# Attention units with two float32 blocks, q and k copied out of PSUM, and a turned selection made by comparing spread slot numbers

**Profiler page.** The page is one execution under the profiler, slowest core; times in us unless marked ns, Lnnn a source line. Parts: engine busy times, 40 slices in busy tenths (PEclk is TensorE's granted clock), DMA queues, the critical chain, the costliest instruction groups (busy, mean ns, idle before and its releaser), DMA issues. The chain is left out here.

```text
span 449.0 us, 8222 instructions
## 1 busy us (share of the span) xinstructions
PE 406.6 (91%) x2666; PEld 342.0 (76%) x2666; DVE 329.6 (73%) x730; ACT 264.0 (59%) x503; POOL 160.7 (36%) x131
## 2 busy tenths in 40 slices
PE   0988988799999999999979999999998895889995
PEld 0567756677888888888868888888887684678793
DVE  2566544879898999989968998998987637883333
ACT  2155627557667767767756676676666246756431
POOL 6720122345534644644635355356354001000000
PEclk9999999999999999999999999999999997699999
DMA  8300000075000000000000000000000000000001
GB/s 231 123 1 0 3 0 1 0 203 219 2 1 1 1 1 2 1 1 1 2 4 1 0 1 0 1 0 1 0 1 0 2 1 0 1 1 1 1 1 48
DMA packets 7509, 9.67 MB, mean 22 GB/s; under 512 B 371, under 2 KB 4270, under 8 KB 7470
## 3 DMA queue, kind: packets, MB, share of 16 engines
q1 hardware_dynamic: 5646, 7.11, 5.2%
q10 hardware_dynamic: 1824, 2.10, 1.6%
HBM read 8.68 MB, written 0.52 MB: 21 GB/s over the span
## 5 line engine op out<-in xcount | busy, mean ns | idle before, releaser
L1423 PEld LDWEIGHTS pair<-v_s,probs_T 128*128 128x128 f32 x1024 | 132.8, 191 | 8.0 <-ACT probs_T L648 0.7
L1423 PE MATMUL pair<-v_s,probs_T 128*128 128x129 f32 x1024 | 134.9, 275 | 0.2 <-ACT probs_T L648 0.2
L648 ACT ACTIVATE probs_T<-bank 128x512 f32<-128x512 f32 x128 | 72.7, 593 | 74.6 <-PE bank L1411 74.5
L968 DVE TENSOR_REDUCE negmax<-pair 128x1 f32<-128x512 f32 x128 | 88.1, 688 | 16.0 <-PE pair L1392 14.1
L475 POOL TENSOR_TENSOR q_s<-kq,k_s 64x512 fp32r<-64x512 f32 x29 | 37.1, 1278 | 114.3 <-DVE k_s L947 114.2
L465 POOL TENSOR_TENSOR qk_rstd<-qk_ms,minus_half 128x8 f32<-128x8 f32 x32 | 56.7, 1773 | 21.2 <-DVE qk_ms L932 18.3
L1392 PE MATMUL pair<-k_s,q_s 128*128 128x512 f32 x128 | 57.7, 451 | 5.4 <-DVE negmax L968 3.4
L1406 PE MATMUL bank<-q_s,k_s 128*128 128x512 f32 x128 | 55.7, 435 | 0.0
L1411 PE MATMUL bank<-q_shift,k_low 128*128 128x512 f32 x128 | 50.6, 395 | 1.4 <-DVE q_shift L975 0.7
L475 POOL TENSOR_TENSOR k_low<-kq,k_s 64x512 fp32r<-64x512 f32 x29 | 37.1, 1279 | 2.2
L988 DVE SCALAR_TENSOR_TENSOR x_att<-pair,o_rec,x_att 128x128 f32<-128x128 f32 x128 | 36.1, 344 | 1.9
(11 more groups left out here) (279 smaller groups left out, 694.2 us busy)
## 6 DMA issues: line engine op xcount, KB each, us to landing
fc_raw<-in_L_cond_fc2s_dram SPq DMA_DIRECT2D x1, 2048.0 KB, 15.0
x_in<-in_x_dram ACTq DMA_DIRECT2D x1, 512.0 KB, 4.2
w<-in_L_cond_mlp_w_dram SPq DMA_DIRECT2D x2, 256.0 KB, 3.3
wout<-in_L_cond_Wout_dram SPq DMA_DIRECT2D x1, 512.0 KB
b_all<-in_L_cond_b2s_dram SPq DMA_DIRECT2D x1, 512.0 KB, 11.6
out_dram<-final SPq DMA_DIRECT2D x2, 256.0 KB, 3.4
film<-in_L_cond_film_w_dram SPq DMA_DIRECT2D x2, 128.0 KB, 5.7
wq<-in_L_cond_q_w_dram SPq DMA_DIRECT2D x1, 64.0 KB, 7.4
```

The source lines that it names most:

```text
L648: act.activation(probs_T[:, k % 2, :], bank[2 + k % 2][:, :], ACT.Exp).then_inc(exp_done, 1)
L968: dve.tensor_reduce(negmax[:, c:c + 1], bank[0][:, :], AX, ALU.max, negate=True).then_inc(max_done, 1)
L1423: last = pe.matmul(pair4[:, c // 2, c % 2 * (D + 1):(c % 2 + 1) * (D + 1)], probs_T[:, k % 2, c * P:c * P + P], v_s[:, r % (2 * PAIRS), k, :],
```

**Starting point.**

| what | value |
|---|---|
| median of 3 runs | 450.45 us |
| the profiled execution: its time, its span | 450.74 us, 449.0 us |
| TensorE (PE) busy, of the span | 406.6 us (91%) |
| VectorE (DVE) busy | 329.6 us (73%) |
| ScalarE (ACT) busy | 264.0 us (59%) |
| GpSimd (POOL) busy | 160.7 us (36%) |
| 120 to 200 us (attention): PE, DVE, ACT, POOL busy | 79.88, 72.03, 55.02, 41.73 us |
| 390 to 410 us (selection, gather): PE, DVE, ACT busy | 18.05, 17.10, 11.66 us |

**Computes.**

```python
b, n, d = x.shape
shift = jax.nn.silu(t) @ W_ada.T + b_ada
h = _ln(x, ln1_g, ln1_b) + shift
qkv = (h @ Wqkv.T).reshape(b, n, 3, H, HD)
q = _ln(qkv[:, :, 0].transpose(0, 2, 1, 3), qn_g, qn_b)
k = _ln(qkv[:, :, 1].transpose(0, 2, 1, 3), kn_g, kn_b)
v = qkv[:, :, 2].transpose(0, 2, 1, 3)
scores = jnp.einsum('bhnd,bhmd->bhnm', q, k) / jnp.sqrt(jnp.float32(HD))
attn = jax.nn.softmax(scores, axis=-1)
o = jnp.einsum('bhnm,bhmd->bhnd', attn, v)
o = o.transpose(0, 2, 1, 3).reshape(b, n, H * HD)
x = x + o @ Wout.T
tok = x.reshape(-1, d)
gate = jax.nn.softmax(tok @ Wgate.T, axis=-1)
k_cap = bs // E
vals, idx = jax.lax.top_k(gate.T, k_cap)
idx_flat = idx.T.reshape(-1)
w = vals.T
g = _ln(tok[idx_flat], mlp_g, mlp_b).reshape(k_cap, E, d)
y = jnp.einsum('ked,ehd->keh', g, fc1s) + b1s
y = jax.nn.gelu(y, approximate=True)
y = jnp.einsum('keh,edh->ked', y, fc2s) + b2s
y = y * w[..., None]
tok = tok.at[idx_flat].add(y.reshape(-1, d))
```

**Patch.** In a unit, the order of TensorE's work becomes: scores 0, transposed scores 0 and 1, scores 1, project, scores 2, transposed scores 2, turn, mix 0, mix 1, scores 3, transposed scores 3, mix 2, the transpose of the maxima, mix 3. ScalarE copies q and k out of PSUM (`piece_copy`), puts v in its place at once, and takes the copy of k's high part from VectorE. GpSimd makes the mean's addition, with the division by HD moved into the affine columns. In the expert stage the transposes of the one-hot selection go; instead a product of the slot numbers with the identity spreads each expert's slot numbers over all partitions, and a comparison with the partition's number (on VectorE for experts 0 to 3, in two steps on ScalarE for 4 to 7) gives the turned selection.

```diff
@@ GpSimd
-            def piece_scale(p, lows_before):
-                wait(pool, ss_done, p + 1)
-                wait(pool, normed, p)
+            def piece_scale(p, p_in, lows_before):
+                wait(pool, sq_summed, p + 1)
                 wait(pool, lows_done, 2 * lows_before)
-                pool.tensor_tensor(qk_rstd[:, :, :].rearrange("p c t -> p (c t)"),
+                wait(pool, rstd_done, p)
+                wait(pool, normed, p - 1)
+                pool.tensor_tensor(qk_ms[:, :, :].rearrange("p c t -> p (c t)"),
+                                   qk_ss[:, :, :].rearrange("p c t -> p (c t)"),
+                                   head_eps[:, :], ALU.add).then_inc(mean_ready, 1)
+                wait(pool, mean_ready, p + 1)
+                pool.tensor_tensor(qk_rstd[:, p_in % 2, :, :].rearrange("p c t -> p (c t)"),
                                    qk_ms[:, :, :].rearrange("p c t -> p (c t)"),
                                    minus_half[:, 0:2 * NC], ALU.pow).then_inc(rstd_done, 1)
@@ ScalarE, a unit
+            def piece_copy(p, p_in):
+
+                wait(act, normed, p - 1)
+                act.activation(qk_raw[:, p_in % 2, :, :], in_banks(p)[:, :, 0:2 * HD], ACT.Copy)\
+                   .then_inc(qk_taken, 1)
+
             def piece_v(p, p_in):
 
-                wait(act, qkv_done, p + 1)
-                wait(act, v_placed, p - 1)
-                act.activation(v_new[:, p_in % 2, :, :], in_banks(p)[:, :, 2 * HD:2 * HD + D], ACT.Copy)\
-                   .then_inc(v_taken, 1)
-
-            def piece_place(p, p_in):
-
-                wait(act, v_taken, p + 1)
                 wait(act, pv_done, pair_free(p, p_in))
                 heads, chunks = p_in // 2 % PAIRS * 2, p_in % 2 * 2
                 act.activation(v_s[:, heads:heads + 2, chunks:chunks + 2, 0:D],
-                               v_new[:, p_in % 2, :, :].rearrange("p (c h) d -> p h c d", h=2), ACT.Copy)\
+                               in_banks(p)[:, :, 2 * HD:2 * HD + D].rearrange("p (c h) d -> p h c d", h=2), ACT.Copy)\
                    .then_inc(v_placed, 1)
@@ def time(u, r, head):
+                if back:
+                    keys_exp(u - 1, 0)
+                    keys_exp(u - 1, 1)
                 if isinstance(u, int) and u == 2:
                     q_high_beside(2, 2)
                 if due(u, 0, UNITS - 2):
                     q_high_beside(u + 1, r + 1)
-                if back:
-                    keys_exp(u - 1, 0)
-                    keys_exp(u - 1, 1)
+                if arriving:
+                    piece_square(u + 3)
+                    piece_copy(u + 3, r + 3)
                 if turning:
                     piece_affine(u + 2)
-                if arriving:
-                    piece_square(u + 3)
-                if turning:
-                    q_high(u + 2, r + 2)
-                if arriving:
-                    piece_v(u + 3, r + 3)
                 if back:
                     keys_exp(u - 1, 2)
                 if turning:
-                    piece_place(u + 2, r + 2)
+                    q_high(u + 2, r + 2)
                 if back:
                     keys_exp(u - 1, 3)
+                if turning:
+                    k_high_beside(u + 2, r + 2)
+                if arriving:
+                    piece_v(u + 3, r + 3)
@@ VectorE, a unit
             def piece_ss(p):
                 wait(dve, sq_done, p + 1)
-                wait(dve, ss_done, p)
+                wait(dve, mean_ready, p)
                 dve.tensor_reduce(qk_ss[:, :, :], qk_sq[:, :, :, :], AX, ALU.add).then_inc(sq_summed, 1)
-                wait(dve, sq_summed, p + 1)
-                wait(dve, rstd_done, p)
-                dve.tensor_scalar(qk_ms[:, :, :], qk_ss[:, :, :], 1.0 / HD, EPS1, ALU.mult, ALU.add)\
-                   .then_inc(ss_done, 1)
@@ def time(u, r, head):
-                if due(u, 1, UNITS):
-                    shift_row(u - 1, r - 1)
                 if live:
                     row_max(u, 0)
-                if turning:
-                    piece_norm(u + 2, r + 2)
-                if due(u, 2, UNITS + 1):
-                    unit_out(u - 2, r - 2)
+                if leaving:
+                    unit_out(u - 2, r - 2, 0)
                 if live:
                     row_max(u, 1)
                 if turning:
-                    piece_high(u + 2, r + 2)
+                    piece_norm(u + 2, r + 2)
+                if leaving:
+                    unit_out(u - 2, r - 2, 1)
                 if live:
                     row_max(u, 2)
                 if due(u, 0, UNITS - 4):
                     piece_ss(u + 3)
                 if turning:
-                    k_high_beside(u + 2, r + 2)
+                    piece_high(u + 2, r + 2)
                 if live:
                     row_max(u, 3)
+                    shift_row(u, r)
@@ TensorE, a unit: def time(u, r, head):
                 if live:
                     scores(u, r, 0)
-                if due(u, 2, UNITS + 1):
-                    mix(u - 2, r - 2, 3)
                 if back:
                     scores_T(u - 1, r - 1, 0)
                     scores_T(u - 1, r - 1, 1)
                 if live:
                     scores(u, r, 1)
-                if due(u, 0, UNITS - 3):
-                    turn_piece(u + 2, r + 2)
                 if due(u, 0, UNITS - 4):
                     project(u + 3, r + 3, head)
                 if live:
                     scores(u, r, 2)
                 if back:
+                    scores_T(u - 1, r - 1, 2)
+                if due(u, 0, UNITS - 3):
+                    turn_piece(u + 2, r + 2)
+                if back:
                     mix(u - 1, r - 1, 0)
-                    scores_T(u - 1, r - 1, 2)
                     mix(u - 1, r - 1, 1)
                 if live:
                     scores(u, r, 3)
...
                 if live:
                     shifts(u, r)
+                if back:
+                    mix(u - 1, r - 1, 3)
@@ the expert stage: VectorE
+            def turned_rows(c):
+
+                dve.wait_ge(rows_dve, c + 1)
+                dve.tensor_scalar(onehot_T[:, 0:4, c * P:c * P + P],
+                                  bank[3 + c % 2][:, :].rearrange("p (e n) -> p e n", e=4), slot_number[:, 0:1], None,
+                                  ALU.is_equal).then_inc(hotT_dve, 1)
@@ ScalarE
-                for q in range(2):
-                    act.wait_ge(hotT_done, 2 * c + q + 1)
-                    act.activation(onehot_T[:, 4 * q:4 * q + 4, c * P:c * P + P],
-                                   bank[5 + q][:, :].rearrange("p (e n) -> p e n", e=4), ACT.Copy)\
-                       .then_inc(hotT_copied, 1)
+                far = tn_sq[:, c % 2 * NC:(c % 2 + 1) * NC, :].rearrange("p t d -> p (t d)")
+                act.wait_ge(rows_act, c + 1)
+                act.activation(far, bank[5 + c % 2][:, :], ACT.Square, bias=slot_number[:, 1:2]).then_inc(apart, 1)
+                act.wait_ge(apart, c + 1)
+                act.activation(onehot_T[:, 4:8, c * P:c * P + P], far.rearrange("p (e n) -> p e n", e=4), ACT.Relu,
+                               bias=1.0, scale=-1.0).then_inc(hotT_act, 1)
@@ TensorE
+            def slot_rows(dst, c, q):
+
+                for e in range(4):
+                    last = pe.matmul(dst[:, e * P:e * P + P],
+                                     slot_bf[:, c, 4 * q + e:4 * q + e + 1].to_broadcast([P, P]), ident_bf[:, :],
+                                     start=True, stop=True)
+                return last
...
-                for q in range(2):
-                    if c:
-                        pe.wait_ge(hotT_copied, 2 * c - 1 + q)
-                    turn4(bank[5 + q], [onehot[:, c, 4 * q + e, :].bitcast(F32) for e in range(4)])\
-                        .then_inc(hotT_done, 1)
+                wait(pe, apart, c - 1)
+                slot_rows(bank[5 + c % 2], c, 1).then_inc(rows_act, 1)
...
-            slot_weights(0, range(TC // 2))
             pe.wait_ge(fcT_copied, 2 * E)
+            slot_rows_dve(0)
+            slot_rows_dve(1)
+            slot_weights(0, range(TC))
+            slot_rows_dve(2)
+            slot_rows_dve(3)
             up(0)
-            slot_weights(0, range(TC // 2, TC))
+            pe.wait_ge(apart, TC)
+            slot_weights(1, range(TC))
+            slot_rows_dve(4)
+            slot_rows_dve(5)
+            up(1)
+            slot_rows_dve(6)
+            slot_rows_dve(7)
+            turn_weights(0)
             for e in range(E):
-                if e + 1 < E:
+                if 0 < e < E - 1:
                     up(e + 1)
+                if e == 0:
+                    pe.wait_ge(hotT_dve, TC)
                 down(e)
```

(96 more changed lines are left out.)

59 lines of the change are left out of this document (26 added, 33 removed).

**Estimate beforehand.** TensorE's own sequence was taken to bound the attention units; exits and waiting gain up to 11 us over about 30 of 32 units, ScalarE gives back 2 to 3, experts gain 2: 440 us, 433 to 447 with 8 chances in 10.

**After the run.** The edit saved 1.0% of the run time.

The changed kernel takes 445.71 us (median of 7 runs, 444.76 to 446.28), the kernel before 450.45 us (median of 7, 447.97 to 454.12): a ratio of 0.9896, 95% interval 0.9855 to 0.9936. It is faster by 1.0%, some 4.7 us, where 440 us and a gain of 10 us were forecast; the range of 433 to 447 holds the time, the size of the gain was about half of the forecast.

The account below looks back on a forecast made before the run.

Parts of the forecast that it names:

- three exits from float32 work: On TensorE in each attention unit: three fewer exits from float32 blocks, about 0.07 us each, save 0.22 us per unit.
- 0.16 us of waiting before the transpose of the maxima: In each attention unit TensorE waits 0.16 us for VectorE, which loses the mean and the copy of k's high part.
- Two to three us given back by ScalarE's chain: In the attention units the last exponential now stands before a mix, expected to give back some 2 to 3 us.
- 2 us in the expert stage: Eight token chunks each lose 0.87 us of transposes, but the 1.24 us comparison bounds a chunk: 2 us gained.

Follow-up runs that it names:

- that stage reordered: Changed kernel with chunk 4's spread rows ahead of the second slot weights and the first down product waiting for 7 of VectorE's 8 turned parts: 445.02 us.
- the attention part alone: Every edit of the change up to the end of the attention, with the expert stage of the kernel before: 447.64 us, ratio 0.9917.
- the expert part alone: The kernel before with only the change's expert stage edits, its attention left as it was: 448.68 us, ratio 0.9936.

**Why the prediction was right in direction and twice too large.**

- **The main cause.** The change gained 1.0%, 4.7 us, and gathering the float32 products into two blocks gave nothing of it. What the attention gained is a wait that went when work moved from VectorE to ScalarE and GpSimd; what the new order gave and took beside it nearly cancels. With the same work moved and the old order kept, five float32 blocks in each unit, the kernel took 443.05 us and a unit 8.40 us; the change takes 445.71 and 8.44, the kernel before 450.45 and 8.53. In the old order the mean and the copy of k's high part stood ahead of the fourth row maximum and delayed it by half a microsecond, and TensorE waited 0.12 us on average before the transpose of the maxima; now it does not wait there. The mean took 1.16 us in that place because it ended only behind GpSimd's operation on k's low part (206.86 after 206.82 us); where GpSimd was not at that operation, it took 0.17. Not shown is whether the new order would have lost this wait without the moved work: with a mean put back on VectorE the kernel took 445.90 us, but at that place GpSimd was idle and the mean took 0.17 us only.
- **The step that failed: three exits from float32 work at about 0.07 us, 0.22 us per unit, 6 to 7 us in all.** An exit costs nothing that could be measured. The prediction took the 0.31 us behind a float32 block for 0.24 us of product and 0.07 of switching. In a kernel of their own, 24 alternations and a single one of the same products took 32.34 and 32.49 us; with four blocks in place of two the changed kernel took 445.50 us against 445.71. By the reading that fits these, the 0.08 us belongs to the float32 products before it: each float32 product shows as two records, which cost 0.111 us each, eight 0.89, but the next start is recorded 0.81 after the first. The Trainium skill (Perfetto Trace Analysis, section "Summary: the profiler window per engine type") says that a TensorE instruction's reported start is when it begins to prefetch its data, and that its end is an estimate; an early start of 0.08 us agrees with that.
- **0.16 us of waiting before the transpose of the maxima.** The wait was real and it went, but the size was misread in the same way: of 0.97 us between the starts, 0.89 was the mix itself and not 0.81, so the wait in that unit was 0.08 us. In the units between it was mostly 0.14 to 0.17. That 0.12 on average, 3 us in all, came out near the 0.16 and 5 us of the prediction is in part luck.
- **A new wait that the prediction did not see.** With mix 3 no longer behind scores 0, only four short products stand between scores 0 and scores 1, too few for the row maximum in between. The weight load of scores 1 is held 0.29 us, and this costs 0.15 us in each unit: with one of the six projection products moved ahead of scores 1 the period fell from 8.44 to 8.29 us, the time to 438.35 us. Without this wait the new order is worth 0.11 us in a unit, from 8.40 with the moved work in the old order to 8.29; two holds of 0.24 us in TensorE's weight loads, before the turn and before scores 2, are in the trace of the one and not of the other. What each of the two costs was not separated. So as it stood the new order lost more than it won, and the moved work paid for it.
- **Two to three us given back by ScalarE's chain.** Not seen: between 120 and 330 us the only wait of TensorE's products in the changed kernel is 2.1 us for a row maximum in unit 16, where the hardware loop turns, and row maxima are the only results that its weight loads wait for. The last exponential was in time. The loss allowed for was of the right order, about 4 us (27 units at 0.15), but of another wait.
- **2 us in the expert stage.** The direction was right. A chunk went from 1.80 to 1.22 us. TensorE's own products fill the 1.22; the comparison, which the prediction took as the bound at 1.24 us, takes 1.15 there. VectorE's comparisons for half of the experts came behind the gather and held the first down product, so that 1.1 us was left; with that stage reordered, 2.2 us were.
- **The sum.** 27 units at 0.09 us are 2.5 us, the first and last units and the loop's turn about 2 in a run that had the attention part alone, the experts 1.1. The changed kernel's own profile has the loop's turn against it (12.37 us for unit 16, 10.8 in that run), so its trace shows 3.0 us in the attention and not 4.6. By the medians the attention part alone gained 4.4 us and the expert part alone 3.3, which is more together than the 4.7 of the change; unit 16 may be part of that, and the rest stays open.

**What to carry to other kernels.**

Do not read a switching cost from the distance between two TensorE starts: take the length of a long row of the same products (here 0.111 us a record) and see whether the distance still has a remainder. When an engine at its limit is reordered, look at each single-buffered result, here one PSUM bank for the scores and the maximum that frees it, and count the work that the new order leaves between its two ends. Here the cheapest mend was one independent product moved into the gap, and moving work off the engine that frees the buffer was worth about as much as the order. An operation's time on one engine can be a wait for another: the same mean took 1.16 us beside GpSimd's work and 0.17 without it, so an operation put back for a test is first to be measured where it stands.

**What the runs showed that was not expected.**

- The clock fell after the loop's turn in some profiles and not in others, behind the same stop. In the changed kernel TensorE waited 2.1 us there and the granted clock of the stretch behind it was 0.83, with both levels in it (0.50, which is 1.2 GHz, from 228 to 230 us, 1.00 from 232 on); with the attention part alone it waited the same 2.1 us and stayed at 1.00. The windows of the two, and in the first the slow stretch by itself (us, busy us of each engine, granted clock, DMA share, GB/s):

```profile
224.00:234.00 10.00, 7.88 (x40) 6.49 (x39) 5.51 (x12) 5.01 (x9) 2.14 (x2) 0.83 0.01 2
...
228.00:230.00 2.00, 2.00 (x6) 1.47 (x5) 1.40 (x4) 0.90 (x2) 0.00 (x0) 0.50 0.00 0
```

```profile
222.00:232.00 10.00, 7.87 (x50) 6.60 (x49) 5.76 (x13) 5.86 (x10) 3.59 (x4) 1.00 0.01 4
```

  The unit took 12.37 us in the first and 10.77 in the second. What decides it was not tried.
- VectorE's mean over 8 numbers in each partition took 0.17 us where GpSimd was idle or at a small operation, and 0.66 to 1.25 us in the 28 executions that ran into GpSimd's operation on k's low part, always to 0.02 to 0.05 us behind its end. Row maxima and sums of squares that ran beside GpSimd's operations on the low parts took what they took elsewhere (0.69 and 0.68 us). Of the 40 us that VectorE's busy time fell by, 28 were this holding (33.3 us for the 32 means, where 32 at 0.17 are 5.4).
- A float32 product of 129 columns took 0.222 us (21.35 us for 96), a float32r product of 512 columns 0.23. The Trainium skill (FP8 and Floating Point Precision, section "TensorE Precision Notes") says that true float32 makes four passes through the array; an estimate by it, 4 x 129 columns at 2.4 GHz, is 0.215 us, and the trace agrees.
- The start-up moves by 3 us from execution to execution: the first transpose of the maxima lay between 93.64 and 96.65 us in the profiles of the changed kernel and its variants. Ranges of single kernels are 1 to 6 us wide, and a gain of 1 us is seen in a stage of the trace and not in the medians.
